# Gated attention and a causal layer with experts: first stage rebuilt, narrower masks, another order of steps

## The edit

In the first function the query weights are loaded in two halves, then the tokens, and the small columns are issued from ScalarE's queue; X goes behind the other weights. TensorE runs 7 matmuls of ones first, 8 unread ones before the gather and 10 in the softmax. The gate matmul of a pair of sequences is issued one step later than its variance matmul, and cbias's matmuls follow them. The selection works in XT and room instead of qs and ks, which are cleared early. `base` is formed before the queries and copied by ScalarE; the one-hot rows SR are formed after the softmax; VectorE adds `base` to 3 of 8 sequences.

In the second function the mask of two score blocks is 256 columns written at two places, after the score matmuls; the first ten score steps alternate between psS and psW; batch 0's first normalized tokens come from VectorE; the places of many steps are others; in the last batch one more hidden half goes ahead, the last expert's sum is one operation on VectorE, and the last result is shared by ScalarE and VectorE.

```diff
-            sp.dma_start(WQKV[:, 0:INNER], wqkvT[:, 0:INNER]).then_inc(ld_wq, 16)
-            sp.dma_start(gcol[:, :], ln_g).then_inc(ld_gate, 16)
...
+            for k in range(2):
+                half = slice(INNER // 2 * k, INNER // 2 * k + INNER // 2)
+                sp.dma_start(WQKV[:, half], wqkvT[:, half]).then_inc(ld_wq[k], 16)
             for j in range(4):
                 sp.dma_start(XT[:, 2 * T * j:2 * T * (j + 1)], xT[:, 2 * T * j:2 * T * (j + 1)]).then_inc(ld_xT[j], 16)
-            sp.dma_start(X[:, :, :], x).then_inc(ld_x, 16)
             sp.dma_start(WQKV[:, INNER:3 * INNER], wqkvT[:, INNER:3 * INNER]).then_inc(ld_w, 16)
             sp.dma_start(WOUT[:, :, :], woutT.rearrange("(c p) d -> p c d", p=P)).then_inc(ld_w, 16)
+            sp.dma_start(X[:, :, :], x).then_inc(ld_x, 16)
...
+            pe.wait_ge(ones_ready, 1)
+            for i in range(WARM):
+                mm(bank[7][:, 0:HALF], ones[:, 0:P], ones[:, 0:HALF], start=True, stop=True)
+            pe.wait_ge(wc_only, 1)
...
+                mm(bank[6][rows_of(j), :], ones64[:, :], sq[:, j % 2, :], start=True, stop=True,
+                   tile_position=(0, 2 * GH * j)).then_inc(v_done, 1)
+                if j:
+                    gate_rows(j - 1)
...
-            for n in range(NH):
-                last = mm(bank[2 + n][:, :], selh[:, n, :], slot[:, :], start=True, stop=True)
-            last.then_inc(sr_ps, 1)
-
+            unread(8)
             pe.wait_ge(ld_x, 16)
...
-            pe.wait_ge(xs_sb, 1)
-            pe.wait_ge(sr_sb, 1)
-            queries_keys(0, bank[0:4], range(4))
             pe.wait_ge(xs_sb, 2)
             mm(bank[5][0:B, 0:D], xm[:, :], Wvo[:, :], start=True, stop=False)
             mm(bank[5][0:B, 0:D], ones8[:, :], bout[:, :], start=False, stop=True).then_inc(base_ps, 1)
-
+            queries_keys(0, bank[0:4], range(4))
...
+            pe.wait_ge(qk1_sb, 1)
+            for i in range(IN_SOFTMAX):
+                mm(bank[2][:, :], keep["identb"][:, :], keep["maskb"][:, :], start=True, stop=True)
...
+WARM, IN_SOFTMAX, BY_DVE = 7, 10, 3
...
-IN_SLOT = {"mask of two": 0.0, "weight": 0.05, "score": 0.1, "mask": 0.3, "maximum": 0.4, "unit": 0.95}
-GATE_AT, SUM_AT, ADD_AT = 1.0, 1.21, 2.82
-UNIT_FROM = 13
-
-SELECT_AT = (2.0, 5.0, 6.0, 6.01)
+IN_SLOT = {"weight": 0.05, "score": 0.1, "mask": 0.15, "maximum": 0.25, "unit": 0.95}
+GATE_AT, SUM_AT, ADD_AT = 1.0, 1.21, 2.02
+
+UNITS = {"usual": (13, 1.0, 3), 6: (13, 1.0, 3), 7: (13, 1.0, 4)}
+
+SELECT_AT = (2.0, 4.8, 5.2, 5.21)
 VALUE_AT = (4.0, 6.5, 6.5, 7.5)
-OF_GROUP = {"keys": -12.05, "queries": -11.4, "shift": -4.3, "again": -3.3, "values": -8.45}
+OF_GROUP = {"keys": -12.05, "queries": -13.6, "shift": -4.1, "again": -3.1, "values": -6.75}
...
+        def scores_in(b, n):
+
+            return psW if b == 0 and n < AHEAD and n % 2 else psS
...
-                            last = mm(psS[:, j, HALF * i:HALF * i + keys],
-                                      qT[row:row + SHIFT, u % 2, P * c:P * c + P],
-                                      kT[row:row + SHIFT, g, 0:keys], start=(len(cs) == 1), stop=(c == 1),
-                                      tile_position=(row, 0))
...
+                            mm(scores_in(b, n)[:, j, HALF * i:HALF * i + keys], qT[row:row + SHIFT, u % 2, P * c:P * c + P],
+                               kT[row:row + SHIFT, g, 0:keys], start=(i == 0), stop=False, tile_position=(row, 0))
...
-                        for j in range(2):
-                            mm(psS[:, j, :], identb[:, :], maskb[:, :], start=True, stop=False)
...
+                        if len(cs) == 2:
+
+                            at = scores_in(b, n)[:, j, :].rearrange("p (k t) -> p k t", t=P)[:, ::C - 1, :]
+                            tri = maskb[:, 0:P].unsqueeze(1).broadcast_to([P, 2, P])
+                        else:
+                            at, tri = scores_in(b, n)[:, j, P * cs[0]:P * cs[0] + P], maskb[:, 0:P]
+                        last = mm(at, identb[:, :], tri, start=False, stop=True)
...
+                    if b == 0:
+                        own(V.tensor_tensor(both[:, :], rs1[:, 0, 0, :], rs1[:, 0, 1, :], ALU.mult))
+                        for c in range(C):
+                            last = V.tensor_scalar(xr[:, c, :], X[:, c, :], mv1[:, 0, c, 0:1], both[:, c:c + 1],
+                                                   ALU.subtract, ALU.mult)
+                        last.then_inc(s["xr_ready"], 1)
...
+                    if (b, n) == (B - 1, NE - 1):
...
+                            last = V.scalar_tensor_tensor(out=acc[:, b % 2, c, :],
+                                                          in0=bank("down", b, n)[:, D * c:D * c + D],
+                                                          scalar=comb[:, c, n:n + 1], in1=acc[:, b % 2, c, :],
+                                                          op0=ALU.mult, op1=ALU.add)
```

More of the change, by code:

```diff
@@ L107, in gated_attention @@
         iota32 = sb("iota32", [P, TOPK])
-        scores, gv, ones512, mask, pos, slot = (idle_q[0:B, T * i:T * i + T] for i in range(6))
-        cur = idle_q[0:B, 6 * T:8 * T].rearrange("b (i t) -> b i t", i=2)
+        scores, mask, pos, slot = (XT[0:B, T * i:T * i + T] for i in range(4, 8))
+        gv, ones = room[0:B, 6, :], room[:, 7, :]
+        cur = room[0:B, 2:4, :]
         top8 = sb("top8", [B, 8])
@@ L234, in _ @@
                                    ALU.subtract))
-            pool.wait_ge(xs_ps, NH)
-            own(pool.memset(keep["ks"][:, :, :, :, :].bitcast(F32), 0.0))
-            own(pool.memset(keep["ks"][:, :, :, :, SHIFT:SHIFT + 2].bitcast(F32), 1.0))
             pool.wait_ge(base_in, 16)
-            for b in range(B):
+            pool.wait_ge(bdT_ready, 1)
+            for b in range(BY_DVE, B):
                 ts = slice(C * b, C * b + C)
@@ L267, in features, with rows_of, gate_rows @@
                 last.then_inc(f_ps, 1)
+            def rows_of(j):
+                return slice(2 * GH * j, 2 * GH * j + 2 * GH)
+            def gate_rows(j):
+                mm(bank[2][rows_of(j), :], w1g[:, :], Fc[:, j % 2, :], start=True, stop=True,
+                   tile_position=(0, 2 * GH * j)).then_inc(g_ps, 1)
             features(0)
+            features(1)
+            pe.wait_ge(consts, 1)
+            pe.wait_ge(wc_ready, 1)
             for j in range(B // 2):
-                if j + 1 < B // 2:
+                if j >= 1 and j + 1 < B // 2:
                     features(j + 1)
                 pe.wait_ge(f_sb, 2 * j + 2)
[L275 to L278, removed]
+                mm(bank[6][rows_of(j), :], ones64[:, :], sq[:, j % 2, :], start=True, stop=True,
+                   tile_position=(0, 2 * GH * j)).then_inc(v_done, 1)
+                if j:
+                    gate_rows(j - 1)
+            gate_rows(B // 2 - 1)
+            for j in range(B // 2):
+                last = mm(bank[7][rows_of(j), 0:1], w1raw[:, :], bcol[:, :], start=True, stop=True,
+                          tile_position=(0, 2 * GH * j))
+            last.then_inc(cb_ps, 1)
             pe.wait_ge(ld_w, 48)
@@ L365, in _ @@
                 last.then_inc(s_ps, 1)
-            values(0, bank[6:8])
-            other = [bank[k] for k in (2, 3, 4, 6)]
-            queries_keys(1, other, range(3))
+            for n in range(NH):
+                last = mm(bank[(4, 6)[n]][:, :], selh[:, n, :], slot[:, :], start=True, stop=True)
+            last.then_inc(sr_ps, 1)
+            pe.wait_ge(base_sb, 1)
+            values(0, (bank[7], bank[5]))
+            other = [bank[k] for k in (2, 3, 0, 1)]
+            queries_keys(1, other, range(2))
+            pe.wait_ge(s_shift, 1)
+            queries_keys(1, other, range(2, 4))
+            pe.wait_ge(qk1_sb, 1)
+            for i in range(IN_SOFTMAX):
+                mm(bank[2][:, :], keep["identb"][:, :], keep["maskb"][:, :], start=True, stop=True)
             pe.wait_ge(bdT_ready, 1)
             pe.wait_ge(v_sb, 2)
-            pe.wait_ge(base_sb, 1)
             for k in range(H):
@@ L380, in _ @@
             last.then_inc(o_ps, 1)
-            queries_keys(1, other, range(3, 4))
+            pe.wait_ge(sr_sb, 1)
+            values(1, (bank[4], bank[6]))
             pe.wait_ge(o_sb, 2)
             for i in range(NI):
-                last = mm(bank[1][:, 0:D], OT[:, i, :], WOUT[:, i, :], start=(i == 0), stop=(i == NI - 1))
+                last = mm(bank[5][:, 0:D], OT[:, i, :], WOUT[:, i, :], start=(i == 0), stop=(i == NI - 1))
             last.then_inc(dl_ps, 1)
-            pe.wait_ge(qk1_sb, 2)
-            values(1, bank[2:4])
         @block.scalar
@@ L425, in _ @@
             A(wexp2[:, :, :, :], wexp2[:, :, :, :], ACT.Copy, scale=0.5)
+            act.wait_ge(base_ps, 1)
+            A(base[:, :], bank[5][0:B, 0:D], ACT.Copy).then_inc(base_sb, 1)
             for g in range(2, 4):
@@ L440, in _ @@
                 act.wait_ge(v_ps, k + 1)
```

(75 more changed lines are left out.)

146 lines of the change are left out of this document (74 added, 72 removed), and 3 rows, old and new, of the table UNREAD_AT.

## The computation

```python
# block 1: 16 heads of 64, attention damped by a gate per token
qkv = x @ w_qkv.T;  q, k, v = split(qkv)
gate = sigmoid(top 32 of scores, else -1e9)       # scores = gelu(LN(mean over heads of q) @ w1.T + b1) @ w2.T + b2
dots = (q k^T) / 8 * gate[i] * gate[j]            # zero unless both tokens are among the 32
x = layernorm(x + softmax(dots) @ v @ w_out.T + b_out)
# block 2: causal attention with 16 heads of 8, then 8 experts of 256, the best 2 of each token
h = rmsnorm(x, g1);  q = h @ Wq;  c = h @ Wdkv;  k, v = c @ Wuk, c @ Wuv
x2 = x + causal_softmax(q k^T / sqrt(8)) @ v @ Wo
t = rmsnorm(x2, g2);  combine = softmax over the top 2 of t @ gate_w
out = layernorm(x + x2 + sum_e combine[e] * (silu(t @ w1[e]) @ w2[e]))
```

## Baseline

| | |
|---|---|
| median of 3 runs | 748.02 us (743.92 to 748.60) |
| profiled execution: its own time, its span | 745.57 us, 743.9 us |
| busy: TensorE, VectorE, ScalarE, GpSimd | 676.1, 487.2, 424.8, 260.9 us |
| first function ends, second begins | about 79 us |
| mean granted TensorE clock | 0.966 |

### Its profile

How to read it: one execution, slowest core, us unless ns; L and a number is a source line. 1 busy time by engine, 2 the same in 40 slices (tenths; PEclk the granted TensorE clock), 3 DMA queues, 4 the chain that set the end, 5 groups by cost and what they waited for, 6 DMA issues and landing times.

```text
span 743.9 us, 14004 instructions
## 1 busy us (share of the span) xinstructions
PE 676.1 (91%) x5398; PEld 434.7 (58%) x5398; DVE 487.2 (65%) x1024; ACT 424.8 (57%) x758; POOL 260.9 (35%) x327
## 2 busy tenths in 40 slices
PE   5798489899999999999999999999999999989784
PEld 1387344355546666666666666666666666656663
DVE  1634336774757777876777687778766866754743
ACT  2613334556666666766676667666757566573332
POOL 5055500221242326332532453343325332442423
PEclk9969779999999999999999999999999999999998
DMA  7500000000000000000000000000000000000000
GB/s 292 173 1 31 1 1 1 2 1 1 1 1 1 1 2 1 15 1 2 1 16 1 2 1 16 1 1 2 16 1 1 1 16 1 1 15 1 1 15 14
DMA packets 9780, 12.15 MB, mean 16 GB/s; under 512 B 1578, under 2 KB 8179, under 8 KB 9459
## 3 DMA queue, kind: packets, MB, share of 16 engines
q1 hardware_dynamic: 9714, 11.26, 4.5%
HBM read 9.16 MB, written 2.10 MB: 15 GB/s over the span
## 4 chain that ended last, share of the span: by engine, by line
PE 62%; DVE 15%; ACT 6%; issue 4%; POOL 2%; POOLq 0%; ACTq 0%; DVEq 0%
PE turn L914 13%; PE psV L972 9%; PE turn L907 8%; PE psW L960 7%; DVE negmax L1140 6%; PE turn L869 5%; PE turn L859 3%; PE psS L943 3%; DVE late L1199 3%; PE psS L947 3%; PE psS L930 2%; ACT prob L1067 2%; PE turn L877 2%; DVE late L1207 1%; ACT X L989 1%
## 5 line engine op out<-in xcount | busy, mean ns | idle before, releaser
L1067 ACT ACTIVATE prob<-psW 128x1024 f32<-128x1024 f32 (+1 forms) x192 | 182.8, 952 | 119.4 <-PE psW L960 117.4
L1140 DVE TENSOR_REDUCE negmax<-psS 128x2 f32<-128x256 f32 (+3 forms) x256 | 204.0, 817 | 44.9 <-PE psS L947 32.3
L791 POOL TENSOR_SCALAR_AFFINE_SELECT prob<-prob 128x512 f32<-128x512 f32 x128 | 80.0, 637 | 272.9 <-ACT prob L1067 272.9
L914 PE MATMUL turn<-wexp,late 128*128 128x128 f32 x1024 | 129.9, 281 | 7.5 <-DVE late L1199 7.5
L1199 DVE SCALAR_TENSOR_TENSOR late<-late,turn 128x512 f32<-128x512 f32 x128 | 87.5, 684 | 73.0 <-ACT late L1037 71.8
L914 PEld LDWEIGHTS turn<-wexp,late 128*128 128x128 f32 x1024 | 120.7, 194 | 15.3 <-issue 14.1
L1037 ACT ACTIVATE late<-turn 128x512 f32<-128x512 f32 x128 | 76.2, 596 | 43.7 <-PE turn L907 41.3
L960 PE MATMUL psW<-qT,kT 26*128 26x256 f32 (+2 forms) x512 | 92.3, 397 | 9.4 <-ACT prob L1067 9.3
L799 POOL TENSOR_TENSOR late<-late 128x512 f32<-128x512 f32 x64 | 81.8, 1278 | 52.2 <-DVE late L1207 52.2
L930 PE MATMUL psS<-kT,qT 24*128 24x256 f32 (+2 forms) x512 | 92.8, 399 | 2.8 <-DVE negmax L1140 2.4
L960 PEld LDWEIGHTS psW<-qT,kT 26*128 26x128 f32 x512 | 42.7, 182 | 87.3 <-issue 64.6
(11 more groups left out here) (243 smaller groups left out, 936.0 us busy)
## 6 DMA issues: line engine op xcount, KB each, us to landing
XT<-in_xT SPq DMA_DIRECT2D x4, 512.0 KB, 5.3
X<-in_x SPq DMA_DIRECT2D x1, 2048.0 KB, 11.1
out<-late SPq DMA_DIRECT2D x8, 256.0 KB, 2.2
WQKV<-in_wqkvT SPq DMA_DIRECT2D x1, 1024.0 KB
late<-in_w SPq DMA_DIRECT2D x1, 1024.0 KB, 5.4
WQKV<-in_wqkvT SPq DMA_DIRECT2D x1, 512.0 KB, 3.6
late<-in_woutT SPq DMA_DIRECT2D x1, 512.0 KB
base_all<-base_rows SPq DMA_DIRECT2D x1, 512.0 KB, 3.4
```

Of the source, the lines that this page charges most:

```text
L791: pool.affine_select(out=blk, in_=blk, compare_op=ALU.is_ge, fill=0.0, base=0, pattern=[[0, 4], [1, P]], channel_multiplier=-1).then_inc(s ...
L914: last = mm(into[:, D * c:D * c + D], hid[:, n % 2, k, P * c:P * c + P], wexp2[:, n, k, :], start=(k == 0), stop=(k == 1))
L1067: A(into, src, ACT.Exp).then_inc(s["exp_ready"], 1)
L1140: last = V.tensor_reduce(negmax[:, u % 2, c, 2 * p:2 * p + 2], psS[:, :, HALF * i:HALF * i + P * (c + 1)], AX, ALU.max, negate=True)
```

## A guess before measuring

The prediction took TensorE to bound the kernel from 140 to 668 us. Its gains, 12 for masks, 11 for the first stage, 4 for the ramp and 4 for the tail, summed to 31 us, so 717 us, range 705 to 732.

## Measured

New time over old: 0.9419, so faster.

The changed kernel takes 703.61 us (median of 4 runs, 700.54 to 705.21) beside 747.04 us for the kernel before; the ratio is 0.9419, with a 95% interval of 0.9372 to 0.9465: 43 us less. The profiled execution took 705.21 us, its span is 703.5 us.

The account below looks back on a forecast made before the run.

Parts of the forecast that it names:

- Masks: Second function, nearly all in the bound stretch: 256 instead of 512 columns halve 0.43 us for each of 64 score pairs, 12 us gained.
- a risk of 749 us: Steady batches: reordered steps make in-order engines wait for one another, 4 us lost in each of eight batches; slower 0.02.
- First function: First stage: earlier tokens, gather at full clock, and queries, one-hot rows and base sum off the chain; some 11 us in all.
- The gather: First stage: it takes 13.92 us at the 0.50 clock, and 7 if the fillers hold it at full speed.
- the tokens come 3 us sooner: First stage: issued in front of seven small loads, tokens come about 3 us sooner, and statistics and selection with them.
- Ramp: Start of the second stage: VectorE makes the first normalized tokens itself and two score buffers alternate; about 4 us gained.
- Tail: Last experts: with both hidden halves issued ahead, five or six lose about 0.8 us each; 4 to 5 us with the shorter end.

## Review

### Why the prediction was wrong

Faster was right; the forecast 717 us with a range of 705 to 732 us missed the measured 703.61 us from above. The main cause of the measured 43 us is that TensorE, which bounds the steady batches (those in the middle, where the attention of one batch and the experts of those before it share the engines), got both less work and a better order of it: with only the masks wide again the kernel took 716.69 us, 13 to 15 us more, and with only the old places of the steps it took 723.59 us, 20 to 23 us more. The prediction had the first in its sum and no term for the second.

- **Masks: right.** The forecast was 12 us from half of 0.43 us for each of 64 pairs. In the trace the narrow pair takes 0.33 us and the wide one 0.54 in the same place; undoing the width alone costs 13 to 15 us, 11.2 in the trace behind the first function.
- **The step that failed: the moved steps stood in the sum at nothing.** The prediction read TensorE as busy for 86.6 us of an 88 us stretch and concluded that what leaves TensorE shortens the span; the moved steps appear in it only as a risk of 749 us. But the order counts at unchanged work. With the old places put back and the masks narrow, a steady batch took 69.90 us, TensorE recorded as busy for 68.87; with the new places it took 67.70 and 67.37, with the same TensorE instructions. So 2.2 us of a batch hung on the order, and 1.5 of them lay inside recorded busy time, where a busy share does not show them. The chain had pointed there: VectorE held 15% of the chain that ended last, and its maxima of the scores 5.4% of it in a steady batch. They hold 10% and 1.7% now, and 18% and 7.3% with narrow masks and all old places. Over five steady batches the new places give 11.2 us, the narrow masks 6.9.
- **Which places.** With the queries' first transposes alone put back 2.2 slots the kernel took 710.91 us, with all five steps of a head group put back 715.65 us, with a batch's own steps put back 709.41 us. Over the five steady batches these cost 3.7, 6.8 and 5.8 of the 11.2 us, so that the last two tables account for all of it there. What the remaining tables give alone was not tried.
- **First function: forecast 11 us, measured 4** (with the rebuilt first function alone the ratio is 0.9944, interval 0.9909 to 0.9978). The gather did speed up as forecast, from 13.92 to 8.10 us, and to 7.33 in the other profiles of the same first function. The step that failed was that the tokens come 3 us sooner, and the statistics and the selection with them. The tokens did land sooner (the last of them at 11.0 instead of 13.0 us), but the small columns, all issued by 5 us on ScalarE's queue, were all there only at 11.9 us, beside loads that kept the DMA engines fully busy (share 1.00); in front of the tokens they had been there by about 6.2 us. The Trainium skill, page "DMA: Bandwidth & Descriptors", section "Issuing engines are not separate DMA queues", says that DMAs started by different engines run on the same 16 DMA engines and interleave. The trace agrees: a second queue did not bring the 752 small packets past the tokens.
- **What the late columns cost.** TensorE stood idle behind them until 12.7 us, the start that its next matmuls had before the change. In three profiles of this first function the statistics then ran at full clock, and the selection began at 28.7 to 29.2 us, at most 1.0 sooner than the 29.69 of before and not 3. In the changed kernel's profile the clock was at 0.50 from 11.7 to 18.5 us, and the selection began at 31.83. With the wait for those columns moved behind the first variances the selection began at 26.91 us and the kernel took 699.94 us; that this is faster than 703.61 is not clear of noise.
- **Fillers in the softmax.** These ten matmuls, whose result nobody reads, seem to have given back some more: VectorE's transposes ended at 67.1 us, but the fillers ended at 69.1 us, and the output matmuls started at 69.0. That is read from the trace; no run left them out.
- **Ramp, from the second function's start to the first full batch: forecast 4 us, the trace shows 9.7.** The forecast had VectorE's own first tokens and the two alternating buffers. The buffers alone are worth 3 us there (5 by the ratios), VectorE's tokens stand 2.6 us sooner in the trace; the new places give 4.2 and the narrow masks 2.5 there, and these overlap. Part of it is clock: with the wait in the first function moved, and the same code behind it, the ramp took 1.6 us more than in the changed kernel, at a mean clock of 0.94 instead of 0.98 in its later part.
- **Tail: forecast 4 us, the trace shows 7.8.** A lone expert, one with no attention beside it, went from 4.28 to 3.17 us, more than the 0.8 us each that was assumed, but only four of them are left at that pace; they make 4.4 us, about the forecast. The other 3.4 us were not separated; up to 1.7 of them are a 3.4 us stretch of half clock that only the trace before has (703.1 to 706.5 us). Taking one hidden half ahead away again was not tried.

### What to carry to other kernels

On in-order engines a high busy share does not say that an engine is never held up: with the old places TensorE was recorded as busy for 68.9 of 69.9 us of a steady batch, and another order of the same instructions still took 2.2 us from it. Look at who stands on the chain that ended last beside it, and price the order of steps as well as the work. Before loads are spread over queues, ask which of them the first consumer waits for; put a wait in front of the one instruction that needs it.

### What the runs showed of the hardware that had not been expected

- The same code ends at different times, with the half clock in different places: the first function of the change ended between 72.2 and 78.1 us in eight profiles, with stretches of half clock at 11.7 to 18.5 us in one and at 24.7 to 31.5 in another. The selection began at 28.7 to 29.2 us where the statistics ran at full clock, at 30.8 to 31.4 with 3.4 us of half clock in them and at 31.8 with 6.8.
- The wait of 3.0 to 3.7 us behind the small columns went with half clock in the statistics in five of eight profiles and with full clock in three, so it does not settle the clock alone. Moving the wait brought the selection about 2 us forward against those three, and 4.9 us against the changed kernel's profile.
- Five loads of one number for each partition or less, and two of 4 KB, took until 11.9 us to land beside a DMA share of 1.00, where they had taken until about 6.2 us in front of the large loads.
- Matmuls that wait can leave no idle time in the record: a pair of scores started 0.20 us late, behind VectorE's maximum, while the pair issued before it was still recorded as busy.
